# Tile 0 conditioned first and in halves, work of the prefix and the adapter reordered, splits of weights moved between engines

## What was changed

Memory is laid out by hand, so that the raw projection and feed-forward weights no longer share slots with the others. The constants come in three loads, the weights of queries and keys ahead of those of the values. Tile 0's session weights are chosen first, and tile 0 is conditioned in halves of 256 columns; its products begin with the passes that need no low part of a weight. VectorE makes the first two high parts and the four low parts of the weights of queries and keys; ScalarE makes the other high parts; GpSimd makes the low parts of the values' and the projection's weights. Prefix, values and the conditioning of later tiles change places. The scale of the feed-forward goes into its weights. In round 3 the prefix scores come first, the adapter of tile 2 is parted around the prefix weights, and the feed-forward of tile 2 is parted around the projection; the bias of the last tile is added by TensorE, and its rounding is done by ScalarE.

```diff
+            sp.dma_start(ints[:, :], ints_d).then_inc(ints_in, 16)
             load_x(0)
+            load_qk(0)
+            sp.dma_start(cst[:, FIRST:MID], cst_d[:, FIRST:MID]).then_inc(ident_in, 16)
+            for c in range(1, KC):
+                load_qk(c)
+            sp.dma_start(cst[:, MID:CST], cst_d[:, MID:CST]).then_inc(cst_in, 16)
             load_x(1)
-            load_wq(0)
+            load_v(0)
             load_x(2)
-            load_wq(1)
+            for c in range(1, KC):
+                load_v(c)
...
+            def hidden_first(k):
+                if k == 0:
+                    pe.wait_ge(x_in[0], 16)
+                    pe.wait_ge(S["w_placed"], 1)
+                for b in range(BPT):
+                    m = pe.matmul(ps[HID * (b % 2):HID * (b % 2 + 1), FIRST_H[k] + b // 2, 0:CH // 2], wsel[rows_of(b), 0, :], x1[rows_of(b), 0, half_of(k)],
+                                  start=True, stop=True, skip_group_check=True)
+                m.then_inc(S["h_first"], 1)
+            def condition_first(k):
+                pe.wait_ge(S["gelu_first"], 2 * k + 2)
+                if k == 0:
+                    pe.wait_ge(w2_in, 16 * 2)
+                for b in range(BPT):
+                    a = slice(HID * (b % 2), HID * (b % 2 + 1))
+                    m = pe.matmul(ps[rows_of(b), FIRST_A[k], 0:CH // 2], w2c[a, :], g[0][a, b // 2, half_of(k)], start=True, stop=True, skip_group_check=True)
+                m.then_inc(S["a_first"], 1)
...
+            def queries_keys_first(order):
+                for c, n in order:
+                    if n == 0:
+                        pe.wait_ge(S["at_high_first"], c // 2 + 1)
+                        pe.wait_ge(S[("qk_high_first", "qk_high")[c // 2]], c % 2 + 1)
+                    if n == 2:
+                        pe.wait_ge(S["at_low_first"], c // 2 + 1)
+                    if n == 1:
+                        done(pe, "qk_low", c)
+                    for third in range(2):
+                        m = product(0, third, c, n, (c, n) == (0, 0), (c, n) == (KC - 1, 1))
                 return m
...
+            def prefix_part(t):
                 done(pe, "suba_done", t)
+                if t == 0:
+                    done(pe, "values_ready", 0)
                 done(pe, "pat_kept", t)
...
+            def adapt_chunks(t, cs):
+                if cs[0] == 0:
+                    for b in range(BPT):
+                        pe.wait_ge(*arrival(BPT * t + b))
+                    done(pe, "xt_kept", t)
+                for c in cs:
+                    for b in range(BPT):
+                        m = pe.matmul(ps[rows_of(b), Y2[0], :], work[:, c * P + TOK * b:c * P + TOK * (b + 1)], table(BPT * t + b)[:, c * CH:(c + 1) * CH],
+                                      start=(c == 0), stop=(c == KC - 1), skip_group_check=True)
...
+            def feed_forward_part(k, ns):
+                t = TILES - 2
+                for n in ns:
+                    a, b = passes[n]
+                    done(pe, ("q_high", "q_low")[a], t)
+                    for c in range(KC):
+                        m = pe.matmul(ps[:, sums_in(t, 0), half_of(k)], (qh, ql)[a][:, c, :], wf[b][:, c, half_of(k)], start=(n == 0 and c == 0),
+                                      stop=(n == 2 and c == KC - 1), skip_group_check=True)
...
+            def feed_forward_last():
+                t = TILES - 1
+                pe.wait_ge(S["bias_split"], 1)
+                for k in range(parts(t)):
+                    for n in range(2):
+                        pe.matmul(ps[:, Z[k], columns(t, k)], ones[:, :], bias_row[n][:, columns(t, k)], start=(n == 0), stop=False, skip_group_check=True)
...
-            for t in range(TILES):
-                for k in range(2):
-                    m = pe.matmul(ps[:, B_Y, HID * t:HID * (t + 1)], select[k][:, chunk(t)],
-                                  wsess[:, k, :], start=(k == 0), stop=(k == 1), skip_group_check=True)
-            m.then_inc(S["w_chosen"], 1)
+            done(pe, "selected", 0)
+            choose(0).then_inc(S["w_chosen"], 1)
             pe.wait_ge(bias_in, 16)
-            pe.wait_ge(S["onehot_ready"], 1)
+            done(pe, "onehot_ready", 0)
             pe.matmul(ps[:, B_BIAS, 0:BATCH], bs8[:, :, :].rearrange("s j h -> s (j h)"), onehot[:, :], start=True, stop=True).then_inc(S["hbias_done"], 1)
+            hidden_first(0)
+            hidden_first(1)
+            pe.wait_ge(b2_in, 16)
+            pe.transpose(ps[:, B_V, 0:1], b2row[:, :], const("blk4", 1)[:, 0:1])
+            done(pe, "selected", 1)
+            choose(1).then_inc(S["w_chosen"], 1)
             for n in range(WARM_ON):
-                pe.matmul(ps[:, B_MIX, :], warm[:, 0:P], warm[:, :], start=True, stop=True)
-            hidden(0)
+                pe.matmul(ps[:, B_Y, :], warm[:, 0:P], warm[:, :], start=True, stop=True)
+            condition_first(0)
+            condition_first(1)
+            turn_first(0)
+            turn_first(1)
+            queries_keys_first([(0, 0), (1, 0), (0, 2), (1, 2)])
+            pe.wait_ge(S["a_out_first"], 2)
+            done(pe, "rest_selected", 0)
+            choose(2)
+            choose(3).then_inc(S["w_chosen"], 1)
+            queries_keys_first([(2, 0), (2, 2), (3, 0), (3, 2), (0, 1), (1, 1), (2, 1), (3, 1)]).then_inc(S["qk_done"], 1)
             hidden(1)
-            condition(0)
-            turn_a(0)
+            prefix(1)
+            prefix(2)
             condition(1)
+            hidden(2)
+            turn(0)
             turn_a(1)
-            queries_keys(0)
-            hidden(2)
-            values(0)
-            turn_prefix()
+            turn_prefix_keys()
             hidden(3)
-            turn(0)
...
-            turn_a(3)
-            for t in range(TILES):
-                more = t + 1 < TILES
+            for t in range(TILES - 1):
                 scores(t)
                 prefix_scores(t)
                 if t:
                     turn_x(t - 1)
-                if more:
+                if t == 0:
+                    condition(2)
+                    condition(3)
+                    values(0)
+                    queries_keys(1, range(2))
+                    turn_a(2)
+                    queries_keys(1, range(2, KC))
+                    turn_prefix_values()
+                else:
                     queries_keys(t + 1)
                 if t:
                     adapt(t - 1)
                 attend(t)
                 turn_prefix_weights(t)
-                if more:
-                    values(t + 1)
+                values(t + 1)
                 if t:
                     turn_q(t - 1)
-                if more:
-                    turn(t + 1)
+                turn(t + 1)
+                prefix_part(t)
                 turn_values(t)
+                if t == 0:
+                    turn_a(3)
                 if t:
                     feed_forward(t - 1)
                 project(t)
-            turn_x(TILES - 1)
-            adapt(TILES - 1)
-            turn_q(TILES - 1)
-            feed_forward(TILES - 1)
+            u, t = TILES - 2, TILES - 1
+            prefix_scores(t)
+            turn_x(u)
+            scores(t)
+            adapt_chunks(u, range(2))
+            turn_prefix_weights(t)
+            adapt_chunks(u, range(2, KC)).then_inc(S["y2_done"], 1)
+            attend(t)
+            turn_q(u)
+            prefix_part(t)
+            turn_values(t)
+            feed_forward_part(0, (0, 1, 2))
+            feed_forward_part(1, (0,))
+            project(t)
+            turn_x(t, (0,))
+            feed_forward_part(1, (1,))
+            turn_x(t, (1,))
+            adapt(t)
+            turn_q(t, (0,))
+            feed_forward_part(1, (2,)).then_inc(S["z_done"], 1)
+            turn_q(t, (1,))
+            feed_forward_last()
         @block.scalar
...
+            def qk_high(c):
+                act.wait_ge(wqk_in[c], 16)
+                act.activation(wq[0][:, c, 0:2 * CH], wq_raw[:, c, 0:2 * CH], ACT.Copy).then_inc(S["qk_high"], 1)
+            def v_high(c):
+                act.wait_ge(wv_in[c], 16)
+                act.activation(wq[0][:, c, 2 * CH:], wq_raw[:, c, 2 * CH:], ACT.Copy).then_inc(S["v_high"], 1)
...
+            def keep_wp(k):
+                act.wait_ge(wp_in, 16)
+                act.activation(flat_c(wp[0][:, pair_of(k), :]), wp_raw[:, KC // 2 * CH * k:KC // 2 * CH * (k + 1)], ACT.Copy).then_inc(S["wp_high"], 1)
...
+            def round_last():
+                t = TILES - 1
+                for k in range(parts(t)):
+                    so_far(act, "z_done", t, k)
+                    act.activation(o[t % 2][:, columns(t, k)], ps[:, Z[k], columns(t, k)], ACT.Copy, bias=MAGIC).then_inc(S["rounded"], 1)
...
+            qk_high(3)
+            masks()
+            v_high(0)
+            v_high(1)
             activate(1)
-            wq_high(0)
-            at_high(0)
-            wq_high(1)
+            v_high(2)
```

(171 more changed lines are left out.)

## What the kernel has to compute

```python
x = x + attention(conditioned(x))     # attention has a prefix of 10 learned keys and values
x = x + ffn(adapter(x))               # one adapter matrix of 8 for each batch entry

def conditioned(x):                   # per entry: rows masked, session weights chosen
    h = gelu(einsum('bct,bch->bht', x * cmask, W_sess[sid]) + b_sess[sid])
    return (einsum('bht,hs->bst', h, W2) + b2) * tmask

def attention(a):                     # 32 heads of 16, 32 rows, causal
    q, k, v = split(a @ w_attn.T)     # 512 x 1536
    q, k = rope(q), rope(k)
    y = softmax(q @ k.T / sqrt(16)) @ v
    y = y + gating * softmax(q @ ak.T / sqrt(512)) @ av     # ak, av: prefix @ w_attn.T
    return y @ w_proj.T

def ffn(x):                           # round to integers, multiply, add bias, round
    w = weight * weight_scale
    return round((round(x / in_scale) * in_scale @ w + bias) / out_scale)
```

## The kernel as it stood

| | us |
|---|---|
| three runs | 149.14, 150.52, 152.85 (median 150.52) |
| span of the profiled execution, slowest core | 149.4 |
| TensorE busy | 132.5 (89%) |
| VectorE busy | 88.7 (59%) |
| ScalarE busy | 52.2 (35%) |
| GpSimd busy | 54.0 (36%) |

### One profiled run, no edit

The page is one execution under the profiler, slowest core; times in us unless marked ns, Lnnn a source line. Parts: engine busy times, 40 slices in busy tenths (PEclk is TensorE's granted clock), DMA queues, the critical chain, the costliest instruction groups (busy, mean ns, idle before and its releaser), DMA issues.

```text
span 149.4 us, 2957 instructions; the slowest of 8 cores (142.3 to 149.4 us)
## 1 busy us (share of the span) xinstructions
PE 132.5 (89%) x1246; PEld 91.1 (61%) x1246; DVE 88.7 (59%) x156; ACT 52.2 (35%) x83; POOL 54.0 (36%) x49
## 2 busy tenths in 40 slices
PE   6996559999779998959999999999999979799980
PEld 2361225555438787658738986873898754787470
DVE  1641994055559799589485254968535498433273
ACT  0218460011795716913101582220158122313110
POOL 6099997007800144211128413013848401003000
PEclk9999965999999999995998899999889999999999
DMA  4978929950796000527103989500399999910202
GB/s 71 267 220 254 384 49 252 235 203 0 272 366 211 0 4 0 169 114 217 68 0 88 340 250 331 190 3 0 83 336 272 318 322 377 292 48 0 75 2 70
DMA packets 7421, 25.22 MB, mean 169 GB/s; under 512 B 2280, under 2 KB 2672, under 8 KB 5360
## 3 DMA queue, kind: packets, MB, share of 16 engines
q0 software_dynamic: 2304, 16.78, 34.4%
q1 hardware_dynamic: 3936, 8.15, 18.1%
q10 hardware_dynamic: 1168, 0.11, 0.6%
HBM read 23.98 MB, written 1.05 MB: 168 GB/s over the span
## 4 chain that ended last, share of the span: by engine, by line
PE 72%; DVE 11%; ACT 6%; issue 6%; DMA 2%; POOL 1%; SPq 0%; DVEq 0%; ACTq 0%
PE ps L309 26%; PE ps L463 7%; PE ps L489 7%; PE ps L441 6%; PE ps L423 3%; PE ps L427 2%; DMA s_cst<-in_cst_d 2%; PE ps L385 2%; PE ps L367 2%; PE ps L340 2%; PE ps L413 2%; PE ps L272 2%; PE ps L402 2%; ACT s_vbd L584 2%; PE ps L476 1%
## 5 line engine op out<-in xcount | busy, mean ns | idle before, releaser
L309 PE MATMUL ps<-s_wq_hi,s_ath 128*128 128x512 f32 x48 | 21.8, 454 | 0.0
L309 PE MATMUL ps<-s_wq_lo,s_ath 128*128 128x512 f32 x48 | 20.5, 426 | 0.0
L309 PE MATMUL ps<-s_wq_hi,s_atl 128*128 128x512 f32 x48 | 20.3, 423 | 0.0
L959 POOL DMA_INDIRECT s_lora<-in_w_lora,s_lora_rows x13 | 12.5, 963 | 8.9 <-DVE s_wf_lo L767 6.1
L463 PE MATMUL ps<-s_lora,s_work 128*32 128x512 f32 (+1 forms) x112 | 14.6, 564 | 0.8 <-ACT s_work L620 0.8
L945 POOL TENSOR_TENSOR s_pa<-s_pa,s_sma 128x320 f32<-128x320 f32 x4 | 3.0, 739 | 33.6 <-DVE s_sma L819 33.6
L936 POOL TENSOR_TENSOR s_kbd<-s_kbd 128x512 f32<-128x512 f32 x4 | 7.2, 1790 | 16.8 <-DVE s_kbd L785 16.8
L309 PEld LDWEIGHTS ps<-s_wq_hi,s_ath 128*128 128x128 f32 x48 | 10.1, 211 | 5.1 <-issue 2.5
L309 PEld LDWEIGHTS ps<-s_wq_hi,s_atl 128*128 128x128 f32 x48 | 10.1, 211 | 2.4
L309 PEld LDWEIGHTS ps<-s_wq_lo,s_ath 128*128 128x128 f32 x48 | 10.2, 212 | 1.8
L463 PEld LDWEIGHTS ps<-s_lora,s_work 128*32 128x32 f32 x112 | 4.7, 109 | 8.3 <-issue 7.1
(11 more groups left out here) (146 smaller groups left out, 284.6 us busy)
## 6 DMA issues: line engine op xcount, KB each, us to landing
s_lora<-in_w_qkv SPq DMA_DIRECT2D x4, 768.0 KB, 12.0
s_x<-in_x SPq DMA_DIRECT2D x4, 256.0 KB, 7.4
s_lora<-in_w_proj SPq DMA_DIRECT2D x1, 1024.0 KB, 7.4
s_lora<-in_w_ffn SPq DMA_DIRECT2D x1, 1024.0 KB, 11.0
out_rows<-s_o_even SPq DMA_DIRECT2D x2, 256.0 KB, 3.2
s_ws<-in_w_scale SPq DMA_DIRECT2D x1, 256.0 KB, 9.4
s_bi<-in_bias SPq DMA_DIRECT2D x1, 256.0 KB, 9.5
out_rows<-s_o_odd SPq DMA_DIRECT2D x1, 256.0 KB, 9.6
```

What stands on the lines that cost most here:

```text
L309: m = pe.matmul(ps[:, third, :], (ath, atl)[a][:, t, c, :], wq[b][:, c, third * CH:(third + 1) * CH], start=(c == 0 and n == 0), stop=(c = ...
L959: pool.indirect_dma_start(table(n), None, lora_src, bass.IndirectOffsetOnAxis(ap=lora_rows[:, n:n + 1].bitcast(U32), axis=0)).then_inc(arr ...
```

## Expected

TensorE was taken to set the pace, unevenly, with a late start and idle stretches. Gains of 5 us through round 0, 2 us by order at the end and 1 us by fewer VectorE steps gave 150.5 - 8 = 142.5 us, range 138 to 148.

## Measured

The kernel after the change takes 136.6 us (median of 4 runs, 135.64 to 136.75) and the kernel before 151.63 us (median of 4, the later run of before among them). The ratio is 0.91, with a 95% interval from 0.8962 to 0.9238. Timed again beside two of the experiments it took 138.35 us against 152.4 us, a ratio of 0.9031 [0.8882, 0.9179]. In the job of the other three experiments the kernel before fell mostly into executions in which one die has a lower clock than the other, so for these three only medians are given, and the readings rest on cores at full clock.

What follows compares the result with a forecast made beforehand.

Steps and rivals of the forecast that it cites:

- First product 8 us earlier, at about 13 us: Start of the kernel: TensorE's first product of queries and keys moves from 21.52 us to about 13 us.
- 3 us waited away again for low parts: Tile 0, before its sum is complete: VectorE's four low and two high parts cost perhaps 3 us of the earlier start.
- About 6 us moved into round 0, not removed: Prefix, other tiles' conditioning and values: about 6 us land in round 0, out of earlier stretches; idle time there hides little.
- 5 us gained from the start to the end of round 0: Start to end of round 0: 5 us together, from the idle 1.97 us and part of the slow clock.
- 3 us at the end, 2 by the order and 1 by the finish: End: tile 2's feed-forward fills projection and residual waits, 2 us of 6.78 us idle; fewer VectorE steps save about 1 us.
- Rounds 1 and 2 keep their work: Rounds 1 and 2: their work is unchanged, and they add no term to the sum.
- the stretch that was read as round 0: Profile before: taken as round 0, with 1.56 us of idle time that could hide little of the moved work.
- Denser matmuls bring the clock down: Other rounds: part of the strongest opposing case, granted clock falls, time stays about 150 us; within 2% had chance 0.15.
- GpSimd, which was also named as a brake: Round 0: GpSimd, with two weights' low parts ahead of prefix weights, holds it back; same opposing case, about 150 us.

## Review

### Why the prediction was right in direction and too small in size

The forecast was 142.5 us, 8 us less than before; measured were 136.6 us, 15.0 us less than 151.63. The main cause of the measured outcome is a shorter way to the end of round 0. It shows in two kernels timed in one job, the full change and the kernel before with three small edits alone: the residual of tile 0 moved up on VectorE, the attention's output turned by transposes, the mask brought in through 32 rows. On the median core the full change reaches round 1 at 55.9 us and the other at 62.5 us, 6.6 us later: its first product of queries and keys comes 9.9 us earlier, the way from there to round 0 is 3.7 us shorter, and round 0 is 6.7 us longer. Close behind come the three edits themselves, which alone took the kernel from 152.4 to 147.27 us. The prediction had the first cause in its sum and left out the second. How the 6.6 us divide among the many edits of the start is in the main read from traces; two of these edits, the order of the first products and the place of the values, were put back alone.

- **First product 8 us earlier, at about 13 us: roughly right.** It came at 15.44 us on the slowest core and at 14.4 us on the median of the eight, 6.3 us earlier than the median of before, 20.7 us. In the later job it came at 14.0 us, 9.9 us earlier than the 23.8 us of the kernel before with the three edits, which has the same start as before; so the start of before varies by some 3 us between executions. Much of the gain is that the conditioning of tile 1 and the first part of the prefix no longer stand ahead of the first product; in before they stood in its way from 17.50 to 21.52 us. Less of it is the smaller load of constants: the first product that chooses session weights starts at 6.2 instead of 7.6 us on the median core. These shares are read from the traces and were not run alone.
- **3 us waited away again for low parts: too much.** Between the first product and round 0, TensorE waits at most 0.6 us for a low part on any core, and 1.1 us just ahead of round 0 on every core.
- **About 6 us moved into round 0, not removed: right.** Round 0 grew from 19.21 to 25.35 us. With the values of tile 0 put back ahead of it, the stretch before grew by 1.35 us and round 0 shrank by 1.49 us, and the time was the same within the intervals.
- **5 us gained from the start to the end of round 0: about right.** It was 5.5 us on the slowest cores of the two profiles, 4.5 us on their median cores and 6.6 us in the later job. Starting with the passes that need no low part is 1.2 us of it: with each chunk's three passes in order again, round 0 began 1.2 us later on a core whose clock stayed up.
- **3 us at the end, 2 by the order and 1 by the finish: the sum nearly right, by terms that miss in opposite directions.** It was 2.4 us. With the old order put back, the end took 29.82 instead of 28.82 us at full clock, so the order gave 1.0 us. The finish gave 1.3 us: the span ends 3.0 us behind the last product and not 4.4 us. The turning and the mask gave 0.7 us that the sum did not have, and the products that now add the bias cost about as much.
- **Rounds 1 and 2 keep their work: wrong, and this is the step that failed.** The sum put these rounds at no gain; they lost 6.7 us on the slowest cores, from 55.3 to 48.6 us. On a core of before at full clock they took 27.50 + 25.59 = 53.09 us. With only the residual of tile 0 moved ahead of the feed-forward's low part on VectorE, round 1 took 25.07 or 25.08 us on all eight cores: 2.4 us went with waits of TensorE behind VectorE's queue, 1.5 us of them the wait for the residual itself. With the output turned by transposes and the mask through 32 rows as well, each round took 24.48 or 24.49 us: 1.2 us in the two rounds were work of TensorE. Another 0.5 us stood in round 2, with a wait of TensorE of 0.3 us for the high part of the quantised tile; three of eight cores keep such a wait under the three edits and none in the kernel after, and what removed it is not shown. 0.4 us are other parts. The remaining 2.2 us of the 6.7 are a lower granted clock of the slowest core of before, 0.90 and 0.95 in these rounds; in round 1 it fell behind the wait and stayed up on all eight cores once the wait was gone. All three edits stand in the diff. The wait of 1.5 us stood in the trace of before, but the stretch that was read as round 0, from 43.84 to 66.40 us, cut it in two, and its first half was taken for idle time of round 0.
- **Denser matmuls bring the clock down: did not happen in the steady rounds.** TensorE is busy for 24.34 of 24.34 us in round 1, at a granted clock of 1.00, and rounds 1 and 2 have 1.00 on all eight cores in both profiles of the kernel after. In round 0 it did fall on one core of the second profile (28.55 instead of 25.4 us), and there it fell behind a wait of 1.03 us. GpSimd, which was also named as a brake, holds TensorE back by 0.7 us in round 0, at the turning of tile 1.

### What to carry to other kernels

Where a diff reorders a lot, list every instruction of the steady rounds that it touches before saying that they keep their work: half of the instructions of a turning, a mask through fewer rows, and one subtraction that stood in a queue ahead of a residual, were worth over a third of this gain. Cut a trace at the first instruction of each round, too: a stretch that ends in the middle of a wait hides it. A wait of TensorE costs more than its length when the clock falls behind it, so a hole of 1.5 us between full stretches is worth looking for. Moving work between two stretches that are both bound by TensorE gives nothing by itself; what gives is the hole that it fills.

### What the runs showed of the hardware

- **The clock falls behind a wait, on some cores and not on others.** Before, TensorE was busy for 0.87 of 1.60 us and then had a granted clock of 0.62 for 4 us, an average of its two levels, 1.2 and 2.4 GHz; a product of 0.4 us at the high level took 0.63 us. With low parts in order it was busy for 0.70 of 2.20 us and then had 0.55 and 0.62. In before, all eight cores had the wait and the clock of round 1 fell on four; with the residual moved, round 1 ran in 25.07 or 25.08 us on all eight. The Trainium skill, TensorE: Matmul & The Clock Gate, section "HAM oscillation — how this bites in real kernels", describes a kernel whose DMA wait of about 3 to 5 us before each tile makes the next one start at the low clock. This trace agrees that a wait brings the clock down, and it shows it behind a wait of 1.5 us for another engine.
- **Turning fp32 data in transpose mode takes half the instructions.** 16 instead of 32 in four rounds, at 272 and 275 ns each, and 0.36 instead of 0.81 us from the start of a group to the next. The Trainium skill, TensorE: Matmul & The Clock Gate, section "Part 4: PE-mode transpose", gives about 275 ns for one transpose in a kernel, beside a figure for bf16; the trace agrees with 272 ns, on fp32.
- **A lasting clock of about 0.8 at the end.** With the last round in its old order, one core ran its last 17.90 us at a mean clock of 0.80, while it was busy for most of it, and six of the eight cores took 32.2 to 33.2 instead of 29.8 us for the last stretch. It is steadier than the falls behind a wait: 0.81 in each stretch of 2 us from 114 to 120 us. No run here tells what set it.
- **A memset on GpSimd and small steps of VectorE that end with it.** These are the first steps of VectorE that need the constants, in before and then in after with GpSimd's memset, on the slowest cores:

```profile
4.84 0.23 DVE L697 TENSOR_SCALAR s_cmask<-s_ints,s_cst 128x16 f32<-128x16 int32 x1 [3.56 <-DMA s_cst<-in_cst_d]
```

```profile
3.14 1.93 POOL L1249 MEMSET s_vbd<- 128x2176 f32 x1
3.29 1.82 DVE L909 TENSOR_SCALAR s_cmask<-s_ints,s_cst 128x16 f32<-128x16 int32 x1 [2.14 <-DMA s_cst<-in_cst_d]
5.17 0.19 DVE L913 TENSOR_TENSOR s_sel<-s_sel,s_cmask 128x32 f32<-128x32 f32 x1
```

The same step took 0.23 us in before, where the memset was over at 3.24 us. In after it ended just behind the memset, however early it began (2.76 to 3.69 us), and the last of these steps starts at 5.17 us on all eight cores. So the small load brought the constants some 2 us earlier, and most of that was not used. That the memset holds VectorE back is read from these lines; no run moved it.
